# Five helper conversions moved into the feed-forward loop, and one scan product moved to another PSUM tile

## The chip, the cores and the metric

One Trainium2 chip, eight cores, each running the same program on its own slice of the tokens. The metric is device microseconds of the slowest core. The engines: PE (matmul) with PEld (its weight loads), DVE (vector), ACT (scalar activations), POOL and SP (which here mostly issue transfers, as ACT also does). Each engine works through its own instructions strictly in the order in which the program emitted them.

## What is computed

A macaron layer on x of shape (4, 4096, 2048): half a quantised feed-forward, a gated linear attention, half a feed-forward again.

```python
x = x + 0.5 * ffn(layernorm(x), gate_w, gate_scale, up_w, up_scale, down_w, down_scale)
x = x + attn(layernorm(x), Wq, Wk, Wog, Wig, Wo, g_norm_w)
x = x + 0.5 * ffn(layernorm(x), ...)              # same weights

# ffn: weights are 8-bit, w = (wq - 128) * scale;  down(silu(gate(x)) * up(x)), inner width 8192
# attn: q = softmax(x Wq^T), k = sigmoid(x Wk^T), v = x, gf = log_sigmoid(-k), one head of 128
#   scan over chunks: A = sum(q_i k_j exp(B_i - B_j)), lower triangle
#                     o = A v + (q exp(B)) S ;  S = S exp(B_last) + (k exp(B_last - B))^T v
#   o = rmsnorm(o) * silu(o Wog^T + x Wig^T) ;  return o Wo^T
```

## The kernel before

Each core owns 2048 tokens and recomputes 256 tokens ahead of them, so the first half works on TT = 2304 tokens (18 tiles of 128), the last feed-forward on 2048. The stages follow one another with a barrier between them: layernorm with transposes and gate/up (`ffn_gu`), down (`ffn_down`), layernorm with the q, k and Wig projections, the scan, the gated output with Wog and Wo, and the second feed-forward.

**Order and waits.** There is no scheduler. `Em.op` and `Em.dma` emit each instruction on its engine at the place where the Python code stands, ahead of it the waits that `dep_wait` works out from buffer objects: a reader waits for the last writer of every `Buf` it reads, a writer for the last writer and all readers of every `Buf` it writes. A `Buf` is a whole tile, not a part of one. The position of an engine's own waits holds back everything emitted later for that engine.

**`ffn_gu`.** Gate and up weights come as 128 blocks of 8 bits (k = 0..127; block k belongs to inner block ib = k // 2). `loadconv(k)` loads block k on SP's queue (`wraw`, two buffers, L374) and converts it on ACT to bf16 (`wbf`, ten buffers, L375). The first WARM = 5 inner blocks (k = 0..9) are held at once and run in a warm-up loop over token groups of 512 (the last of 256), interleaved with the layernorm of these tokens. Then `loadconv(10)` is emitted and the main loop runs ib = 5..63: for each k it emits `loadconv(k+1)`, the matmuls of block k over all 2304 tokens (L127), and their evacuations (ACT silu L405 for gate, DVE product L411 for up), and after each ib a store of the result `hsb` to `h4s` on POOL's queue.

**`auxconv(i)`** (first feed-forward only) turns one of the 48 blocks of Wog, Wig and Wo from fp32 to bf16 in DRAM for later stages: a 1 MB load on SP's queue into `caf`, an ACT copy to `cab` (L391), a 512 KB store on POOL's queue to `wbfa`. `caf` and `cab` have one buffer each, so the load of call i+1 waits for the ACT copy of call i, and the ACT copy for the store before it. Calls 0 to 4 stand in the short loop over `ibw` after the warm-up, ahead of `loadconv(10)`; calls 5 to 47 stand at the end of ib = 5..47; for ib above 47 the call does nothing.

**The scan** runs over 18 tiles p. For an own tile, `math_a(p)` sets up the two score blocks: DVE memset L878; PE product L880 (previous tile's keys with this tile's queries) into `pAT`; DVE copy L884 of it into `PB[:, 768:896]`; PE products L887 and L890 of this tile's own scores, again into `pAT`; DVE masks L893 and L896 into `PB[.., 640:768]`. `math_b(p)` makes the output (PE L918, L922, L926 into `pO`), `prep_a/b1(p+2)` prepare a later tile, `math_m(p)` updates the state: PE L955 into `pM` and then into `pO`, DVE L964 and L969. All parts of tile `PB` are one `Buf` (`BPB`); the instruction after the copy is

```python
em.op("pe", lambda t: t.matmul(
    pAT[0:64, :], PB[:, 256:320], PB[:, 0:128],
    start=True, stop=True), reads=[BPB], writes=[b_pAT])
```

Of the kernel before, what the change touches and what calls it, by code (L numbers as in the profile page):

```python
# [166 lines left out]
def build_program(T_OWN, T_PRE, stop=99, scan_stop=99):  # L167
# [35 lines left out]
    with ExitStack() as ctx:  # L203
# [123 lines left out]
        def drain(gen):  # L327
            if gen is not None:
                for _ in gen:
                    pass  # L330

        def ffn_gu(al, xnT, bxnT, TT_loc, first_call, ln_gen=None):
            tgs = tgroups(TT_loc)
            with ExitStack() as ps:
# [34 lines left out]
                def loadconv(k):  # L369
                    ib, wi = k // 2, k % 2  # L370
                    raw = wsrc["g" if wi == 0 else "u"][0]
                    WB, BWB = s_wbf[k % 10], b_wbf[k % 10]
                    WR, BWR = s_wraw[k % 2], b_wraw[k % 2]
                    em.dma("dS", WR[:, :], raw[ib], writes=[BWR])  # L374
                    em.op("act", lambda a: a.activation(  # L375
                        WB[:, :], WR[:, :], AF.Copy, bias=-128.0),
                        reads=[BWR], writes=[BWB])

                def auxconv(ib):
                    sl = ib % 2  # L380
                    if ib < len(aconv):
                        wi2, cb, src_ap = aconv[ib]
                        if wi2 < 2:
                            em.dma("dS",
                                   s_af[sl][:, :].rearrange(
                                       "p (d c) -> p d c", d=NH),
                                   src_ap, writes=[b_af[sl]])
                        else:
                            em.dma("dS", s_af[sl][:, :], src_ap,
                                   writes=[b_af[sl]])  # L390
                        em.op("act", lambda a, sl=sl: a.activation(  # L391
                            s_ab[sl][:, :], s_af[sl][:, :], AF.Copy),
                            reads=[b_af[sl]], writes=[b_ab[sl]])
                        em.dma("dP", dwbfa[wi2, cb], s_ab[sl][:, :],
                               reads=[b_ab[sl]])

                WARM = 5
# [19 lines left out]
                for (o, wd) in tgs:  # L417
                    drive(ln_gen, lnd, (o + wd + 127) // 128)
                    for kw in range(2 * WARM):
                        ibw, wiw = kw // 2, kw % 2  # L420
# [3 lines left out]
                        else:  # L424
# [3 lines left out]
                               for hc in range(NH)]  # L428
                        em.mm_plan([(pbuf, mms,
                                     bxnT[o // 128:(o + wd + 127) // 128])],  # L430
                                   reads=[BWB])
                        step_evac(ibw, wiw, o, wd, pap, pbuf)
                for ibw in range(WARM):
                    HT, BHT = s_h[ibw % 5], b_h[ibw % 5]
                    em.dma("dV",
                           dh4[0:TT_loc // 128, ibw, :, :]
                           .rearrange("s p t -> p s t"),
                           HT[:, :].rearrange("p (s t) -> p s t", t=128),
                           reads=[BHT])
                    if first_call:  # L440
                        auxconv(ibw)
                drain(ln_gen)
                if 2 * WARM < 2 * NI:
                    loadconv(2 * WARM)
# [1 line left out]
                for ib in range(WARM, NI):  # L446
                    for wi, w in enumerate(("g", "u")):
                        k = ib * 2 + wi
                        WB, BWB = s_wbf[k % 10], b_wbf[k % 10]
                        if 2 * WARM + 1 <= k + 1 < 2 * NI:  # L450
                            loadconv(k + 1)
                        def pslice(o, wdth):
                            if o < 2048:
                                return pG[:, o:o + wdth], b_pG[o // 512]
                            return pG2[wi][:, 0:wdth], b_pG2[wi]
                        plan = []
                        for (o, wd) in tgs:
                            pap, pbuf = pslice(o, wd)
                            mms = [(pap, WB[:, hc * 128:(hc + 1) * 128],
                                    xnT[:, hc * TT_loc + o: hc * TT_loc + o + wd])  # L460
                                   for hc in range(NH)]
                            plan.append((pbuf, mms,
                                         bxnT[o // 128:(o + wd + 127) // 128]))
                        em.mm_plan(plan, reads=[BWB])
                        if w == "g":
                            for (o, wd) in tgs:
                                pap, pbuf = pslice(o, wd)
                                step_evac(ib, 0, o, wd, pap, pbuf)
                        else:
                            for (o, wd) in tgs:  # L470
                                pap, pbuf = pslice(o, wd)
                                step_evac(ib, 1, o, wd, pap, pbuf)
                            HT, BHT = s_h[ib % 5], b_h[ib % 5]
                            em.dma("dV",
                                   dh4[0:TT_loc // 128, ib, :, :]
                                   .rearrange("s p t -> p s t"),
                                   HT[:, :].rearrange("p (s t) -> p s t", t=128),
                                   reads=[BHT])
                            if first_call:
                                auxconv(ib)  # L480
            em.barrier()

        def ffn_down(al, TT_loc, first_call, res_srcs, dst, scale_half):
# [114 lines left out]
        with ExitStack() as ph:  # L598
# [18 lines left out]
            with ExitStack() as ps:  # L617
# [27 lines left out]
                for wi, wsrc_ap in enumerate((dwq, dwk)):  # L645
                    w3 = wsrc_ap.rearrange("(h p) d -> p h d", p=128)
                    for part in range(2):
# [5 lines left out]
                               writes=[b_wqk])  # L653
# [88 lines left out]
                for ng, (o, wd) in enumerate(groups):  # L742
# [5 lines left out]
                        reads=[pbuf], writes=[b_kf])  # L748
# [19 lines left out]
            with ExitStack() as ps:  # L768
# [21 lines left out]
                pM = a2(nc.psum_tensor("pMs", [128, 1024], F32))  # L790
                b_pM = Buf("pM", excl=True)
                pAT = a2(nc.psum_tensor("pATs", [128, 128], F32))
                b_pAT = Buf("pAT", excl=True)
# [76 lines left out]
                def math_a(p):  # L870
                    pi = p % 3
                    own = p >= nPre
                    if not own:
                        return
                    PB, BPB = s_pb[pi], b_pb[pi]
                    PBv, BPBv = s_pb[(p - 1) % 3], b_pb[(p - 1) % 3]
                    if True:
                        em.op("dve", lambda v: v.memset(  # L878
                            PB[64:128, 640:704], 0.0), writes=[BPB])
                        em.op("pe", lambda t: t.matmul(  # L880
                            pAT[:, :], PBv[:, 384:512], PB[:, 128:256],
                            start=True, stop=True), reads=[BPBv, BPB],
                            writes=[b_pAT])
                        em.op("dve", lambda v: v.tensor_copy(  # L884
                            PB[:, 768:896], pAT[:, :]),
                            reads=[b_pAT], writes=[BPB])
                        em.op("pe", lambda t: t.matmul(  # L887
                            pAT[0:64, :], PB[:, 256:320], PB[:, 0:128],
                            start=True, stop=True), reads=[BPB], writes=[b_pAT])
                        em.op("pe", lambda t: t.matmul(  # L890
                            pAT[64:128, 64:128], PB[:, 320:384], PB[:, 64:128],
                            start=True, stop=True), reads=[BPB], writes=[b_pAT])
                        em.op("dve", lambda v: v.tensor_tensor(  # L893
                            PB[0:64, 640:768], pAT[0:64, :], s_umask[0:64, :],
                            ALU.min), reads=[b_pAT, b_c], writes=[BPB])
                        em.op("dve", lambda v: v.tensor_tensor(  # L896
                            PB[64:128, 704:768], pAT[64:128, 64:128],
                            s_umask[64:128, 64:128], ALU.min),
                            reads=[b_pAT, b_c], writes=[BPB])
# [98 lines left out]
                for po in range(nTo):  # L998
# [7 lines left out]
                    for dvc in range(NH):  # L1006
# [9 lines left out]
                        reads=[bpR, b_c], writes=[b_rr])  # L1016
# [3 lines left out]
                        reads=[b_rr], writes=[b_rr])  # L1020
# [8 lines left out]
            for cc in range(NH):  # L1029
                em.dma("dV", s_wo[:, cc * H:(cc + 1) * H], dwbfa[2, cc],  # L1030
                       writes=[b_wo])
            with ExitStack() as ps:
# [4 lines left out]
                for (o, wd) in tgroups(T_OWN):  # L1037
# [3 lines left out]
                        writes=[b_pGo[0]])  # L1041
                    em.op("dve", lambda v, o=o, wd=wd: v.tensor_copy(
                        s_rb[:, o:o + wd], pGo[:, 0:wd]),
                        reads=[b_pGo[0]], writes=[b_rb])
# [20 lines left out]
                for c in range(T_OWN // SW):  # L1065
                    for cb in range(NH):
# [3 lines left out]
                        for g2 in range(SW // 512):  # L1070
# [3 lines left out]
                                   writes=[b_gwi[slw]])  # L1074
                        g0 = (2 * cb) % 4
                        for g2 in range(SW // 512):
# [14 lines left out]
                              reads=gbk + [b_gwi[slw]],  # L1091
                              writes=[b_gof])
                        em.op("act", lambda a: a.activation(
                            s_sg[:, 0:SW], s_gof[:, 0:SW], AF.Silu),
                            reads=[b_gof], writes=[b_sg])
# [8 lines left out]
                              reads=[b_o, b_rb, b_c], writes=[b_gof])  # L1104
# [3 lines left out]
                            reads=[b_gof, b_sg], writes=[b_yb])  # L1108
                    for sub in range(SW // 128):
# [3 lines left out]
                               writes=[b_xr2])  # L1113
                        for half in range(2):
                            bk = [b_pGo[2 * half], b_pGo[2 * half + 1]]
                            em.dep_wait("pe", [b_yb, b_wo], bk)
                            for cc in range(NH):
                                for tg in range(2):
# [18 lines left out]
                                  reads=bk + [b_xr2], writes=[b_xo2])  # L1137
# [89 lines left out]
```

How the kernel before makes its waits and increments, by code:

```python
    def _wait(self, ename, sem_name, val):  # L56
        if val <= 0:
            return
        w = self.waited[ename]
        if w.get(sem_name, 0) >= val:
            return
        self.eng[ename].wait_ge(self.sem[sem_name], val)
        w[sem_name] = val
# [19 lines left out]
    def _finish(self, ins, sem_name, inc, reads, writes):  # L83
        ins.then_inc(self.sem[sem_name], inc)
        self.cnt[sem_name] += inc
        tag = (sem_name, self.cnt[sem_name])
        for b in writes:
            b.last_w = tag
            b.readers = []
        for b in reads:
            b.readers.append(tag)
        return ins
```

## Time and profile before

| | us |
|---|---|
| median of the two timed runs | 8311.7 |
| the two runs | 7706.65 and 8916.75 |
| the profiled execution | 7704.35 |
| its span on the slowest core (core 0) | 7702.9 |
| spans of the eight cores | 7679.1 to 7702.9 |
| TensorE busy on core 0 | 6659.5 |

The span runs from the first to the last instruction of a core. A line number is that of the kernel before; L127 is the matmul in the helper `mm_plan` and L113 the DMA in the helper `dma`, so for these the tile names tell which work it is (`caf<-wog` is the load of `auxconv`, `wraw<-wg` or `wraw<-wu` that of `loadconv`). "issue" is time in which an engine waited for nothing that the profile shows.

### The profile page before, as it was taken

Reading aid. Unit: us, or ns where it says so; the run is one execution under the profiler, and the core shown is the slowest. Engines: PE = TensorE matmul, PEld = TensorE weight load, DVE = VectorE, ACT = ScalarE, POOL = GpSimd, SP = SyncE. Lnnn points to the kernel's source line nnn. Section 1 sums busy time; section 2 is a strip of 40 time slices with the busy share of each in tenths; the row PEclk is TensorE's granted clock in tenths of the full one; section 3 lists DMA queues with packets and bytes.
Section 4 is the critical chain, followed back from the end, with each engine's and each line's share of the span. In section 5 each row is a group of like instructions: output and inputs, shape, how many; then the busy total and the mean of one; then the engine's idle time right before and its main releaser. Section 6 shows DMA issues by size and latency. Waiting matters only on the chain.

```text
span 7702.9 us, 80492 instructions; the slowest of 8 cores (7679.1 to 7702.9 us)
## 1 busy us (share of the span) xinstructions
PE 6659.5 (86%) x32377; PEld 3177.3 (41%) x32377; DVE 1124.1 (15%) x1524; ACT 1560.7 (20%) x1534; POOL 281.1 (4%) x366
## 2 busy tenths in 40 slices
PE   3569999999996998975666995589999999889899
PEld 1235555555542443432334442244444444334344
DVE  2211111111110000012133332211111111000000
ACT  2222222222212011002223002222222222210200
POOL 0000000000000000000000000000000000000000
PEclk9889999999998999986877997799999999999999
DMA  2133333222115444442221432111111111144444
GB/s 69 49 104 85 91 86 87 88 85 57 35 31 141 115 119 117 115 126 100 100 69 59 136 124 100 55 39 39 39 39 39 39 39 39 57 129 115 124 114 107
DMA packets 743465, 635.59 MB, mean 83 GB/s; under 512 B 581952, under 2 KB 623040, under 8 KB 730048
## 3 DMA queue, kind: packets, MB, share of 16 engines
q10 hardware_dynamic: 590208, 257.98, 13.0%
q1 hardware_dynamic: 102304, 196.28, 8.4%
q0 software_dynamic: 50592, 176.18, 7.7%
q8 instruction: 267, 4.37, 0.2%
q14 instruction: 94, 0.77, 0.0%
HBM read 464.69 MB, written 166.72 MB: 82 GB/s over the span
## 4 chain that ended last, share of the span: by engine, by line
PE 84%; DVE 5%; ACT 5%; DMA 4%; issue 3%; DVEq 0%; ACTq 0%; SPq 0%; POOL 0%; POOLq 0%
PE pG L127 49%; PE pD L547 24%; PE pWg L127 3%; PE pGo L1119 3%; ACT wdsb L526 2%; PE pGo L127 2%; DVE lnst L261 1%; DMA gwi<-gwig 1%; DVE lnxn L287 1%; PE pT L297 1%; PE pKq L127 1%; DVE s_S L964 1%; ACT silu L405 0%; DVE hsb L411 0%; DMA caf<-wog 0%
## 5 line engine op out<-in xcount | busy, mean ns | idle before, releaser
L127 PE MATMUL pG<-xn1T,wbf 128*128 128x512 bf16 (+1 forms) x10240 | 2009.5, 359 | 96.2 <-ACT wbf L375 47.2
L547 PE MATMUL pD<-wdsb,hts 128*128 128x512 bf16 x8704 | 1888.4, 380 | 209.9 <-DMA hts<-h4s 209.9
L127 PE MATMUL pG<-xn3T,wbf 128*128 128x512 bf16 x8192 | 1792.8, 382 | 47.9 <-ACT silu L405 23.7
L127 PEld LDWEIGHTS pG<-xn1T,wbf 128*128 128x128 bf16 x10240 | 1001.9, 98 | 1102.9 <-issue 127.1
L547 PEld LDWEIGHTS pD<-wdsb,hts 128*128 128x128 bf16 x8704 | 853.6, 98 | 1244.5 <-issue 223.8
L127 PEld LDWEIGHTS pG<-xn3T,wbf 128*128 128x128 bf16 x8192 | 803.2, 98 | 1036.6 <-issue 90.1
L405 ACT ACTIVATE silu<-pG,s_gs 128x512 bf16<-128x512 f32 (+1 forms) x576 | 382.1, 663 | 2887.9 <-PE pG L127 2887.8
L411 DVE SCALAR_TENSOR_TENSOR hsb<-pG,s_us,silu 128x512 bf16<-128x512 f32 (+1 forms) x576 | 415.2, 721 | 3529.7 <-PE pG L127 3524.0
L375 ACT ACTIVATE wbf<-wraw 128x2048 bf16<-128x2048 uint8 x256 | 478.1, 1899 | 138.6 <-DMA wraw<-wg 135.2
L297 PE MATMUL pT<-s_ident,lnxn 128*128 128x128 bf16 x832 | 97.0, 309 | 469.0 <-DVE lnxn L287 469.0
L526 ACT ACTIVATE wdsb<-wdu 128x8192 bf16<-128x8192 uint8 x32 | 222.1, 7016 | 966.8 <-issue 906.1
L562 DVE TENSOR_TENSOR t<-pD,dsbl 128x1024 f32<-128x1024 f32 x68 | 83.3, 1224 | 1919.2 <-PE pD L547 1919.2
L113 POOL DMA_DIRECT2D h4s<-hsb x128 | 153.2, 1197 | 4098.0 <-DVE hsb L411 4068.3
L297 PEld LDWEIGHTS pT<-s_ident,lnxn 128*128 128x128 bf16 x832 | 84.6, 144 | 484.0 <-issue 484.0
L1119 PE MATMUL pGo<-s_wo,s_yb 128*128 128x512 bf16 x1024 | 224.4, 383 | 15.7 <-DVE s_yb L1105 15.7
L127 PE MATMUL pGo<-s_o,s_wb 128*128 128x512 bf16 x1024 | 226.3, 383 | 10.0 <-DVE s_gof L1087 9.0
L127 PE MATMUL pWg<-xn2T,wigb 128*128 128x512 bf16 x1024 | 226.1, 384 | 0.0
L263 ACT ACTIVATE lnxn<-lnx 128x2048 bf16<-128x2048 f32 x52 | 98.9, 1902 | 523.3 <-DMA lnx<-x1s 513.5
L1119 PEld LDWEIGHTS pGo<-s_wo,s_yb 128*128 128x128 bf16 x1024 | 100.7, 99 | 139.4 <-issue 21.1
L127 PEld LDWEIGHTS pGo<-s_o,s_wb 128*128 128x128 bf16 x1024 | 100.5, 99 | 136.7 <-issue 20.1
L127 PEld LDWEIGHTS pWg<-xn2T,wigb 128*128 128x128 bf16 x1024 | 101.2, 99 | 124.0 <-issue 6.3
L261 DVE TENSOR_REDUCE lnst<-lnx 128x1 f32<-128x2048 f32 x52 | 118.3, 2276 | 27.3 <-DMA lnx<-x1s 13.8
(109 smaller groups left out, 1567.9 us busy)
## 6 DMA issues: line engine op xcount, KB each, us to landing
hts<-h4s ACTq DMA_DIRECT2D x272, 512.0 KB, 4.1
h4s<-hsb POOLq DMA_DIRECT2D x64, 576.0 KB, 5.4
wraw<-wg SPq DMA_DIRECT2D x128, 256.0 KB, 2.7
wraw<-wu SPq DMA_DIRECT2D x128, 256.0 KB, 2.7
wdu<-wd SPq DMA_DIRECT2D x32, 1024.0 KB, 5.5
h4s<-hsb POOLq DMA_DIRECT2D x64, 512.0 KB, 4.8
wbfa<-cab POOLq DMA_DIRECT2D x48, 512.0 KB, 5.5
x1s<-xo POOLq DMA_DIRECT2D x36, 512.0 KB, 3.4
```

The costliest lines, as they stand in the source:

```text
L113: ins = self.eng[ename].dma_start(out_ap, in_ap)
L127: ins = self.nc.tensor.matmul(out_ap, l, r, start=(k == 0), stop=last)
L261: em.op("dve", lambda v: v.reduce_sum(st[:, 0:1], X[:, :], AX.X), reads=[BX], writes=[bst])
L263: em.op("act", lambda a: a.activation(XN[:, :], X[:, :], AF.Square, accum_out=st[:, 1:2]), reads=[BX], writes=[BXN, bsq])
L297: ins = nc.tensor.transpose(pT[half][:, hh * 128:(hh + 1) * 128], XN[:, hc * 128:(hc + 1) * 128], s_ident[:, :])
L375: em.op("act", lambda a: a.activation(WB[:, :], WR[:, :], AF.Copy, bias=-128.0), reads=[BWR], writes=[BWB])
L405: em.op("act", lambda a: a.activation(SL[:, o:o + wd], pap, AF.Silu, scale=scale2[:, ib:ib + 1]), reads=[pbuf, b_c], writes=[BSL])
L411: em.op("dve", lambda v: v.scalar_tensor_tensor(HT[:, o:o + wd], pap, scale2[:, ib:ib + 1], SL[:, o:o + wd], ALU.mult, ALU.mult), reads=[p ...
L526: em.op("act", lambda a, c8=c8: a.activation(s_wd[:, c8 * 8 * HH:(c8 + 1) * 8 * HH], s_wdu8[c8 % 2][:, :], AF.Copy, bias=-128.0), reads=[b ...
L547: last_ins = nc.tensor.matmul(pD[sl][:, tg * 512:(tg + 1) * 512], HB[:, il * 128:(il + 1) * 128], s_wd[:, ic * HH + tg * 512: ic * HH + (t ...
L562: em.op("dve", lambda v, sl=sl, half=half: v.tensor_tensor(s_t1[sl][:, :], pD[sl][:, :], s_dsb[:, half * HH:(half + 1) * HH], ALU.mult), r ...
L1119: ins = nc.tensor.matmul(pGo[:, half * 1024 + tg * 512: half * 1024 + (tg + 1) * 512], s_yb[:, cc * SW + sub * 128: cc * SW + sub * 128 + ...
```

## The change

Two independent edits. In `ffn_gu` the five `auxconv` calls between the warm-up and `loadconv(10)` are dropped, and the call in the main loop is shifted by five, so that calls 0 to 47 now stand at the end of ib = 5..52. In `math_a` the product L880 and its copy L884 use the first 128 columns of `pM` in place of `pAT`.

```diff
                            HT[:, :].rearrange("p (s t) -> p s t", t=128),
                            reads=[BHT])
-                    if first_call:
-                        auxconv(ibw)
                 drain(ln_gen)
                 if 2 * WARM < 2 * NI:
                     loadconv(2 * WARM)
...
                             if first_call:
-                                auxconv(ib)
+                                auxconv(ib - WARM)
             em.barrier()
...
                         em.op("pe", lambda t: t.matmul(
-                            pAT[:, :], PBv[:, 384:512], PB[:, 128:256],
+                            pM[:, 0:128], PBv[:, 384:512], PB[:, 128:256],
                             start=True, stop=True), reads=[BPBv, BPB],
-                            writes=[b_pAT])
+                            writes=[b_pM])
                         em.op("dve", lambda v: v.tensor_copy(
-                            PB[:, 768:896], pAT[:, :]),
-                            reads=[b_pAT], writes=[BPB])
+                            PB[:, 768:896], pM[:, 0:128]),
+                            reads=[b_pM], writes=[BPB])
```

## Rows read from the trace of the kernel before

**Rows 1.** The page: span, TensorE's busy time, and the last chain's shares by engine.

```profile
span 7702.9 us, 80492 instructions; the slowest of 8 cores (7679.1 to 7702.9 us)
...
PE 6659.5 (86%) x32377; PEld 3177.3 (41%) x32377; DVE 1124.1 (15%) x1524; ACT 1560.7 (20%) x1534; POOL 281.1 (4%) x366
...
PE 84%; DVE 5%; ACT 5%; DMA 4%; issue 3%; DVEq 0%; ACTq 0%; SPq 0%; POOL 0%; POOLq 0%
```

**Rows 2.** Chain that ended last, 407 to 468 us: start us, us, what.

```profile
407.27 12.40 PE pG L127 x112
...
420.13 1.91 ACT cab L391
...
422.17 8.23 DMA caf<-wog
...
455.20 3.25 SPq L113
...
458.55 7.57 DMA wraw<-wu
...
466.55 1.90 ACT wbf L375
```

**Rows 3.** Timeline, warm-up's end: start us, us, engine, line, operation [idle before <-releaser].

```profile
37.57 417.53 SPq L113 DMA_DIRECT2D caf<-wog  x5
...
419.76 0.47 ACT L405 ACTIVATE silu<-pG,s_gs 128x256 bf16<-128x256 f32 x1 [3.02 <-PE pG L127]
...
468.59 61.72 PE L127 MATMUL pG<-xn1T,wbf 128*128 128x512 bf16 x298 [47.18 <-ACT wbf L375]
```

**Rows 4.** Timeline of the second feed-forward, where its warm-up ends.

```profile
5068.48 3.70 ACT L375 ACTIVATE wbf<-wraw 128x2048 bf16<-128x2048 uint8 x2
...
5068.73 11.60 PE L127 MATMUL pG<-xn3T,wbf 128*128 128x512 bf16 x53 [0.93 <-ACT silu L405]
```

**Rows 5.** TensorE alone by stretch: window, busy us (instructions), granted clock, DMA share, GB/s.

```profile
407.00:421.40 14.40, 14.15 (x129) 1.00 0.19 42
...
468.50:480.00 11.50, 11.41 (x42) 0.79 0.58 175
```

**Rows 6.** All engines by stretch: window, PE, PEld, DVE, ACT, POOL busy; clock, DMA.

```profile
500.00:1770.00 1270.00, 1270.00 (x6535) 639.17 (x6533) 141.73 (x204) 353.30 (x328) 72.86 (x82) 1.00 0.30 87
...
1717.30:1748.40 31.10, 31.10 (x162) 15.62 (x161) 3.48 (x5) 8.62 (x8) 1.75 (x3) 1.00 0.29 87
...
2246.25:2277.37 31.12, 31.12 (x161) 15.67 (x160) 3.49 (x5) 6.82 (x7) 1.22 (x1) 1.00 0.09 20
```

**Rows 7.** Timeline of the start, and one transfer group: engine queue, count, KB, median us.

```profile
40.41 0.34 ACTq L113 DMA_DIRECT2D lnx<-x_pre  x1
...
49.24 0.69 DVE L309 COPY xn1T<-pT 128x1024 bf16<-128x1024 bf16 x1 [2.38 <-ACT xn1T L303]
50.25 2.29 DVE L261 TENSOR_REDUCE lnst<-lnx 128x1 f32<-128x2048 f32 x1 [0.31 <-DMA lnx<-x_pre]
...
lnx<-x_own ACTq DMA_DIRECT2D x16, 1024.0 KB, 4.9
```

**Rows 8.** Timeline of one pass of the scan, its `math_a`.

```profile
4071.36 0.11 DVE L878 MEMSET s_pb<- 64x64 bf16 x1
...
4071.62 0.27 PE L880 MATMUL pATs<-s_pb 128*128 128x128 bf16 x1 [4.26 <-DVE s_pb L878]
4072.06 0.29 DVE L884 CAST s_pb<-pATs 128x128 bf16<-128x128 f32 x1 [0.59 <-PE pATs L880]
...
4072.60 0.29 PE L887 MATMUL pATs<-s_pb 128*64 128x128 bf16 x1 [0.72 <-DVE s_pb L884]
```

**Rows 9.** Waits in the scan, 3950 to 4146: us in total, times, longest.

```profile
PE pATs L887 <- DVE s_pb L884: 11.5, 16, 0.7
```

## Prediction

> **What bounds the kernel now.** I read the page first: TensorE is busy 6659.5 us of a span of 7702.9, and the chain that ended last lies on PE for 84% [rows 1]. So an edit can pay in two ways only: by taking out time in which PE stands still on that chain, or by making PE's own work shorter. This change leaves PE's work as it is. I therefore looked in the chain of waits and in the timeline at the two places that are edited, and asked what PE waits for there.
>
> At the end of the warm-up of the first feed-forward the chain leaves PE and goes through the helper conversions [rows 2]: an ACT copy `cab`, a load `caf<-wog`, again a copy, and so on, then SP's issue of the next weights, the load `wraw<-wu`, the conversion `wbf`. The timeline gives the size: PE starts the first matmul of the main loop at 468.59 after 47.18 us of idling, and what released it is the conversion `wbf` [rows 3]. Only ACT, SP and the DMA engines work in the hole. The reader is to see an ordering fault there, not a shortage: SP issued the first `caf` load at 37.57 and then stood in its queue until 455 [rows 3], because the second load waits for an ACT copy that stands behind the whole warm-up. The weights of k = 10 were queued behind it.
>
> In the scan PE is far from full. One pass of `math_a` is a relay between DVE and PE [rows 8], with PE waiting 0.7 us per pass for the copy L884, 11.5 us over 16 passes [rows 9].
>
> **Edit 1a, the hole.** Removed there are five ACT copies, four `caf` loads on SP's queue (the first was issued at 37.57) and five stores on POOL's queue. What is late next? The matmuls of k = 10 need `wbf` 10, so block 10's 8-bit load and its ACT conversion. The load is now right behind the first ten on SP's queue, and its buffer is free once block 8 is converted, before ACT's queue gets past the ten conversions at 40.41 [rows 7], some 380 us ahead of need; likewise block 11. The conversion stands behind the last warm-up silu, which starts at 419.76 [rows 3]; directly behind it ACT now starts the `cab` copy, at 420.13 [rows 2]. I put the conversion in exactly that slot. It lasts 1.90 us [rows 2], so it ends at 422.03, and PE follows it at the distance it has now: the conversion starts at 466.55 and PE at 468.59, 2.04 us later [rows 2, 3]. PE starts at 420.13 + 2.04 = 422.17 and not at 468.59: **46.4 us** less. The last warm-up matmul ends at 468.59 - 47.18 = 421.41, so a hole of 0.76 us stays. The second feed-forward has this order already, with no helper calls, and there PE goes from warm-up to main loop without a hole: one run of 53 matmuls from 5068.73, while ACT makes two conversions from 5068.48 [rows 4]. There the last group has 512 tokens and covers the conversion; here it has 256 and covers it in part, which is the 0.76.
>
> **Edit 1b, the clock.** In the warm-up's last stretch PE has a granted clock of 1.00, that is 2.4 GHz. After the hole it has 0.79 over 11.5 us [rows 5]: part of the stretch at 1.2 GHz, until the work brings it back. At a mean of 0.79 the stretch does 9.1 us worth of full-speed work; **2.4 us** are lost and come back with the hole. Could the 0.76 us that stay cost the same? In the warm-up of the second feed-forward PE idles 0.93 us before the run at 5068.73, and that run's 53 matmuls take 11.60 us, 0.219 each [rows 4], no slower than in the main loop (31.12 us for about 161 records, with a clock of 1.00; 0.193 on average over wide and narrow ones) [rows 6]. 0.219 is a wide matmul at full clock, so I take nothing; the bound is again 2.4 us.
>
> **Edit 1c, where the five calls go.** They land at ib = 48..52, which had none. A call brings to one inner block a copy of 1.9 us on ACT, a 1 MB load on SP between two weight loads, and a store on POOL behind that of `hsb`. The price can be read off, since ib = 5..47 carry such a call now: a block with one fills a window of 31.10 us with PE busy for all of it, and one without fills 31.12 us [rows 6]; ACT works 8.62 and 6.82 us in them, DMA share is 0.29 and 0.09. PE covers both, so moving them costs 0. Without this cover it would be 5 x 1.9 = 9.5 us of ACT time. Behind the moved ACT copy stands only the conversion of the next block, due half an inner block later. The last call comes at ib = 52, 11 blocks or some 340 us ahead of the barrier, and `wbfa` is first read after it. The same edit shifts all helper loads by five blocks, also from ib = 5 on, where they stood already; nothing new there. POOL now sends the warm-up stores of `hsb` one after another, and the first of their buffers is written again only in the up half of ib = 5, over 15 us of PE work later [rows 6].
>
> The Trainium skill has a rule that speaks against this move: "DMA: Bandwidth & Descriptors", section "Issuing engines are not separate DMA queues", says that transfers of all issuing engines run on the same 16 engines and interleave, so the loads do compete with the weights. By that rule the weight loads of five blocks get slower; by the rows PE does not see it, and the sum stays.
>
> **Edit 1d, the start.** The first `caf` load leaves the start too, where it was issued at 37.57, 2.84 us before `lnx<-x_pre` [rows 3, 7]. That load was followed by the DVE reduction at 50.25, 9.8 us later, against 4.9 us for the same size elsewhere [rows 7]. With a faster load the DVE is next: its copy ends at 49.93, and the wait on the load was 0.31 us [rows 7]. So 0.3 us, and at most another 0.6 from the last 8-bit load beside it. I take 0.5; the bounds are 0 and 1.
>
> **Edit 2, the scan.** For what it looks to do: L887 no longer writes the tile that the copy L884 reads, so PE need not wait. But L887 also reads `BPB`, and the last writer of `BPB` is L884 itself, since the copy's target is a part of the same `PB`. `dep_wait` gives the same DVE count as before. The wait of 0.72 us [rows 8] stays with its full length. Other waits that move: L880 now has to follow `pM`'s last reader, L964 of the pass before, which on the DVE stands ahead of the memset L878 that L880 waits for anyhow [rows 8]; and its last writer, L955, which PE did before it idled 4.26 us [rows 8]. L887 loses its wait on PE's own L880. One short wait instruction more, one less. L955 of this pass now waits for L884, long past. I take 0. If the copy's wait were gone, L887 would start some 0.7 us earlier in each of 16 passes: 11.5 us [rows 9] is the lower bound; upward, one extra wait per pass of at most the 0.15 us that lie between the memset's end and L880 [rows 8], 2.4 us.
>
> Here the Trainium skill bears on it: "PSUM — Partial Sum Buffer", section "PSUM bank collisions raise a hardware error", says that the chip neither arbitrates nor stalls when two engines meet in a bank. By it another bank gives no time of itself, only through the semaphores; if there were such a stall, some of the 0.29 us of the copy could come back, at most 4.6 us in 16 passes by the copy's row.
>
> **Sum.** 46.4 + 2.4 + 0.5 + 0 = 49.3 us off the profiled execution's own 7704.35: 7655.0 us, a ratio of 0.9936. This execution agrees with the faster of the two timed runs (7706.65); the shown median of 8311.7 is the middle of that and 8916.75, and a run as long as the latter is not what I forecast. From 7706.65 the same sum gives 7657.
>
> **Rivals.**
> *The scan's wait goes as well* (a relay without the copy): 7655.0 - 11.5 = 7643.5. For it: the tile does change. Against: `BPB`.
> *Another wait takes the hole's place.* With the helper chain gone, the load or conversion of block 10 or 11, or an `hsb` store whose buffer is needed, could hold PE. One load at the 7.57 us of this stretch plus a conversion of 1.90 [rows 2] gives 9.5 us: 7664.5. Against it: block 10's buffer is free hundreds of us ahead.
> *The edit does nothing*, since the helper work is needed in the hole or is paid back at ib = 48..52 in full: 7704. Against it are the equal block times [rows 6].
> *Slower: the clock.* The main loop would go on without the rest of 47 us, and with all eight cores dense, the granted clock could fall. Its place is the stretch from 422 us on; it outweighs 49 us if PE's 6659.5 us become 0.74% longer, so at a mean clock lower by that; slower by 2% (154 us) asks for 3%. Against it: 1.00 throughout 1270 us of unbroken matmuls [rows 6].
>
> **From cases to numbers.** Forecast 0.80, scan too 0.05, another wait 0.07, nothing 0.04, clock 0.04. The likeliest gives 7655. The cores of one execution differ by 24 us [rows 1], and which is the slowest may change; with that, the 11.5 us of the scan below and the 9.5 us of another wait above, the range is 7630 to 7690. A measurement of this kernel can tell about 2% from no change, 154 us; all cases but part of the last stay inside. Within 2%: 0.94; faster 0.03; slower 0.03.
>
> **What would show it.** PE's idle time before the first 128x512 run after the warm-up should be 0.8 us, released by `wbf`, not 47; the granted clock in the 12 us after it 1.00; `cab` copies should run to ib = 52, about 1900 us; inner blocks 48 to 52 should stay at 31.1 us. In the scan PE's wait for L884 should still be 0.7 us per pass. I am wrong if PE waits again soon after 422, or if a stage not edited changes by more than a few us.

## Result

The changed kernel takes 0.9937 of the time before, with a 95% interval of 0.9922 to 0.9953. The forecast ratio was 0.9936. The five executions that enter this ratio took 7652.84 to 7659.42 us; the profiled one took 7655.55, with a span of 7654.1 on its slowest core (core 5), against the forecast 7655. The record lists one more execution, of 7677.63 us, which is not among the eleven timed ones.

| us | before | changed |
|---|---|---|
| median of all timed runs | 8091.53 (10) | 8178.01 (11) |
| profiled execution | 7704.35 | 7655.55 |
| spans of its eight cores | 7679.1 to 7702.9 | 7629.2 to 7654.1 |

The median cannot be understood without one more fact: in six of the eleven runs of the changed kernel the cores of one die (cores 0 to 3 or 4 to 7), or of both, had a granted TensorE clock of 0.80 to 0.87 in the mean instead of 0.93, and took 8160 to 8744 us where their die alone was affected, while the other die's cores stayed at 7629 to 7657, so that every ratio, span and row below is of cores at 0.93.

The page of the changed kernel, the lines that answer to [rows 1]:

```profile
span 7654.1 us, 80491 instructions; the slowest of 8 cores (7629.2 to 7654.1 us)
...
PE 6663.2 (87%) x32377; PEld 3180.3 (42%) x32377; DVE 1124.3 (15%) x1524; ACT 1560.6 (20%) x1534; POOL 281.2 (4%) x366
```

TensorE does the same 32377 matmuls in nearly the same time (6663.2 us, before 6659.5); the span is 48.8 us shorter. The timeline of core 5 where the warm-up ends, to set beside [rows 3] (start us, us, engine, line, operation, idle before and its releaser):

```profile
422.63 0.47 ACT L405 ACTIVATE silu<-pG,s_gs 128x256 bf16<-128x256 f32 x1 [3.02 <-PE pG L127]
423.01 3.70 ACT L375 ACTIVATE wbf<-wraw 128x2048 bf16<-128x2048 uint8 x2
...
425.05 35.17 PE L127 MATMUL pG<-xn1T,wbf 128*128 128x512 bf16 x178 [0.77 <-ACT wbf L375]
...
425.50 0.86 SPq L113 DMA_DIRECT2D caf<-wog  x1
...
443.10 1.90 ACT L391 ACTIVATE cab<-caf 128x2048 bf16<-128x2048 f32 x1
```

Behind the last silu ACT now makes the two conversions `wbf`, and PE has idled 0.77 us where it idled 47.18. On all eight cores this wait is 0.8 to 1.0 us; before it was 44.9 to 50.0, in the median 46.6. The first helper load follows when PE is already at work. By stretch of the same core (window, busy us and instructions of PE, PEld, DVE, ACT, POOL; granted clock, DMA share, GB/s):

```profile
425.05:436.55 11.50, 11.50 (x54) 5.25 (x55) 0.00 (x0) 3.72 (x4) 1.22 (x1) 1.00 0.83 216
...
500.00:1770.00 1270.00, 1270.00 (x6534) 639.25 (x6533) 142.92 (x205) 352.06 (x326) 73.11 (x82) 1.00 0.30 87
...
1870.00:1901.10 31.10, 31.10 (x162) 15.63 (x161) 3.48 (x5) 8.62 (x8) 1.78 (x2) 1.00 0.28 87
```

The clock behind the change-over is 1.00, not 0.79 as in [rows 5]; there are 54 matmuls in these 11.5 us and not 42. The last row is the length of one block, among the five that newly carry a helper call: PE is busy for all of it, as in [rows 6]. The scan, beside [rows 8]:

```profile
4013.76 0.11 DVE L876 MEMSET s_pb<- 64x64 bf16 x1
...
4014.12 0.27 PE L878 MATMUL pMs<-s_pb 128*128 128x128 bf16 x1 [4.37 <-DVE s_pb L876]
4014.56 0.29 DVE L882 CAST s_pb<-pMs 128x128 bf16<-128x128 f32 x1 [0.69 <-PE pMs L878]
...
4015.00 0.28 PE L885 MATMUL pATs<-s_pb 128*64 128x128 bf16 x1 [0.61 <-DVE s_pb L882]
```

The line numbers are lower by two. The second PE product (L885) still waits for the copy, 0.61 us and not 0.72; in exchange the first product comes 0.25 us after the memset's end and not 0.15. From the memset to the second product it is 1.24 us in both kernels.

To compare stages I took from both traces, for each of the eight cores, the first and last start of the matmuls of each tile; the numbers are medians over the cores, in us, with those of three experiments told below.

| stretch | before | changed | calls only (e1) | split (e4) | no memset (e9) |
|---|---|---|---|---|---|
| start to first `pG` matmul | 76.3 | 75.1 | 74.9 | 74.6 | 74.6 |
| first to last `pG` matmul, first feed-forward | 2230.1 | 2186.0 | 2182.2 | 2183.1 | 2183.8 |
| from there to first projection | 1163.0 | 1163.8 | 1160.4 | 1163.4 | 1162.4 |
| projections to first `pM` product | 464.5 | 463.6 | 463.6 | 463.1 | 464.3 |
| scan, first `pM` product to first `pGo` | 256.8 | 256.8 | 256.7 | 244.4 | 222.3 |
| gated output | 557.5 | 560.6 | 559.8 | 559.1 | 560.1 |
| second gate/up | 1942.5 | 1940.6 | 1938.2 | 1936.0 | 1937.5 |

The gain lies in one stage, the first feed-forward's gate/up. Single cores differ by up to 15 us in the long stages. What differs is the warm-up: from the first matmul of the main loop to the last `pG` matmul of the stage it is 1837.5 to 1838.8 us before, 1838.4 in the median, and 1835.8 to 1836.0 in the changed kernel, 1836.0 in the median.

### The profile page after: what moved, and what is told of

Its sections match the earlier page's. It is cut to its first block, busy times and chain, and to the rows that moved or that the text cites. A ratio compares the mean times of both kernels' runs of the same rounds, so it can differ in the third digit from the quotient of the medians.

```text
span 7654.1 us, 80491 instructions; the slowest of 8 cores (7629.2 to 7654.1 us)
## 1 busy us (share of the span) xinstructions
PE 6663.2 (87%) x32377; PEld 3180.3 (42%) x32377; DVE 1124.3 (15%) x1524; ACT 1560.6 (20%) x1534; POOL 281.2 (4%) x366
## 4 chain that ended last, share of the span: by engine, by line
PE 84%; DVE 5%; ACT 5%; DMA 3%; issue 3%; DVEq 0%; ACTq 0%; SPq 0%; POOL 0%; POOLq 0%
PE pG L127 50%; PE pD L545 24%; PE pGo L1117 3%; PE pWg L127 3%; ACT wdsb L524 2%; PE pGo L127 2%; DVE lnst L261 1%; DMA gwi<-gwig 1%; DVE lnxn L287 1%; PE pT L297 1%; PE pKq L127 1%; DVE s_S L962 1%; DMA wdu<-wd 0%; ACT silu L405 0%; DVE hsb L411 0%
## 5 line engine op out<-in xcount | busy, mean ns | idle before, releaser
L127 PE MATMUL pG<-xn3T,wbf 128*128 128x512 bf16 x8192 | 1791.8, 382 | 47.9 <-ACT silu L405 23.7
```

The costliest lines, as they stand in the source:

```text
L127: ins = self.nc.tensor.matmul(out_ap, l, r, start=(k == 0), stop=last)
```

## The experiments

**One edit at a time.** e1 has the two hunks of the diff in `ffn_gu` alone, e2 the one in `math_a`.

> Only the first edit: the helper calls moved, the scan as before. If the whole gain comes from the hole at the end of the warm-up (46 us, plus 2.4 us of low clock behind it), the ratio to the kernel before is 0.9937, PE's idle time before the first 128x512 run of the main loop is 0.8 us, and the scan's wait for L884 is 11.5 us in 16 passes as before. The rival, that the new PSUM tile carries part of the gain, expects up to 11.5 us less gain: 0.995.

Measured: ratio 0.9934, interval 0.9891 to 0.9977; PE's wait at the change-over 0.8 to 1.0 us on all cores; scan 256.7 us, and there (us in total, times, longest us)

```profile
PE pATs L885 <- DVE s_pb L882: 11.5, 16, 0.7
```

> Only the second edit: the product and its copy in pM, the helper calls as before. If the wait stays because L887 still reads the buffer object that the copy L884 writes, the ratio is 1.000: PE's wait for the copy gets shorter by one wait instruction (11.5 to 9.9 us in 16 passes, 0.10 each), its wait for the memset longer by the same (63.5 to 65.1). The rival, that the tile carries part of the gain, expects 7692 us, 0.9985.

Measured: no ratio, but spans of 7679.6 to 7697.0 us on cores 0 to 3, where the kernel before has 7679.1 to 7702.9. The hole is there with 45.8 to 48.5 us, the scan has 256.8, and its waits (core 2) are

```profile
PE pMs L880 <- DVE s_pb L878: 65.1, 15, 4.4
...
PE pATs L887 <- DVE s_pb L884: 9.9, 16, 0.7
```

1.6 us went from the one wait to the other. The first edit carries the whole gain, the second none.

**Is it the order, or the work?** e3 takes nothing out of the kernel before and moves one line:

```diff
+                loadconv(2 * WARM)
                 for ibw in range(WARM):
                     HT, BHT = s_h[ibw % 5], b_h[ibw % 5]
...
                 drain(ln_gen)
-                if 2 * WARM < 2 * NI:
-                    loadconv(2 * WARM)
```

> The kernel before with one line moved: the load and conversion of block 10 stand ahead of the five helper calls, not behind them; nothing is taken out. If the order on the ACT and SP queues makes the hole, it splits: 0.8 us before block 10 (PE at 422), then PE stands after block 10, at about 438, since block 11's load, its conversion and block 10's silu stand behind the five calls, until about 471: 33 us. Gain 13 us, 7691 us, ratio 0.998. The rival, that the helper work itself takes DMA or ACT time that PE must give up wherever it stands, expects one hole of 47 us moved and no gain.

The timeline of core 1:

```profile
423.97 15.72 PE L127 MATMUL pG<-xn1T,wbf 128*128 128x512 bf16 x80 [0.77 <-ACT wbf L375]
...
466.18 1.91 ACT L391 ACTIVATE cab<-caf 128x2048 bf16<-128x2048 f32 x1 [9.29 <-DMA caf<-wog]
468.00 1.89 ACT L375 ACTIVATE wbf<-wraw 128x2048 bf16<-128x2048 uint8 x1
...
469.80 3.58 ACT L405 ACTIVATE silu<-pG,s_gs 128x512 bf16<-128x512 f32 x5
...
470.61 5.61 PE L127 MATMUL pG<-xn1T,wbf 128*128 128x512 bf16 x15 [30.92 <-ACT silu L405]
```

PE runs block 10 and then stands for 30.92 us, until ACT gets past the five copies to block 11's conversion and to the silu of block 10. On cores 0 to 3 this second hole is 30.9 to 36.7 us, median 32.9, where 33 was expected. Their gate/up stage is 2217.9 us in the median against 2230.1: 12.2 us less, 13 expected. No ratio could be formed; the one execution with all cores at 0.93 took 7697.05 us, and the kernel before, in the same set, 7700.26 and 7705.78 (expected 7691). The helper transfers overlap PE's 15.7 us of work on block 10, about half of a 31.1 us block, without slowing it, so it is the order that costs.

**What one call costs there.** e5 has ten calls in the short loop, e6 one behind it, with the main loop's calls shifted to match. From the edit of e5:

```diff
                     if first_call:
-                        auxconv(ibw)
+                        auxconv(2 * ibw)
+                        auxconv(2 * ibw + 1)
```

> The kernel before with ten helper calls in the short loop after the warm-up in place of five (two per store of hsb); the main loop's calls follow on. If each call in that place costs PE one pass through load, copy and store of the single buffers, the hole grows by five passes of about 10 us, from 47 to 97 us, and the time to about 7755 us. If the hole were mostly the fixed start of the main loop, it would grow by the five ACT copies alone, 10 us.

> The changed kernel with call 0 left between the warm-up and block 10, calls 1 to 47 in the main loop. Its load is then issued about 38 us into the kernel again. The hole grows by one ACT copy, from 0.8 to 2.7 us; at the start the second layernorm tile may wait again for its load, by 0 to 1 us depending on the core. The time should be 2 to 4 us over the changed kernel's. It tells apart what one call costs where its load is early (1.9 us) from what each further call costs (10 us).

PE at the change-over, e5 (core 2) and e6 (core 4):

```profile
526.09 4.36 PE L127 MATMUL pG<-xn1T,wbf 128*128 128x512 bf16 x10 [98.98 <-ACT wbf L375]
```

```profile
425.41 104.96 PE L127 MATMUL pG<-xn1T,wbf 128*128 128x512 bf16 x523 [2.78 <-ACT wbf L375]
```

In the median over the cores the hole is 0.8 us with no call, 2.6 with one, 46.6 with five and 96.1 with ten (e5: cores 0 to 3). The first call costs 1.8 us, an ACT copy, as its load was made long before; each further one of the five costs (46.6 - 2.6) / 4 = 11.0, and each of the next five (96.1 - 46.6) / 5 = 9.9: a load, a copy and the way between them through the single buffer. e5's cores 0 to 3 end at 7727.6 to 7748.6 us; I expected about 7755. e6's slowest core has 7655.5 us, 1.4 above the changed kernel's, and 2 to 4 were expected; that is within what cores differ by.

**How much a main-loop block hides.** e7 and e8 put two and three calls at the end of each block, until all 48 are made:

```diff
                             if first_call:
-                                auxconv(ib - WARM)
+                                for q in range(2):
+                                    auxconv(2 * (ib - WARM) + q)
```

> The changed kernel with two helper calls at the end of each inner block from ib = 5 to 28, in place of one up to 52. The second call's load waits for the first call's copy, about 10 us, and behind it stands the next weight block, which has about 15 us (half an inner block). If the cover is that half block, PE stays busy in windows of 31.1 us and the time stays at 7655 us. If helper transfers cost PE by themselves, the windows get longer by some us each.

> The changed kernel with three helper calls at the end of each inner block from ib = 5 to 20. Two copies and two loads of about 10 us together now stand ahead of the next conversion: 20 to 25 us against a cover of some 15 us. PE should wait 5 to 10 us in each of these 16 blocks, 80 to 160 us in all, 7735 to 7815 us, with PE released by the conversion wbf. If the cover were a whole inner block or the loads overlapped, no wait would appear.

A window of 498 us, 16 blocks of e7, in e7 (core 5) and in e8 (core 1), PE's wait in e8 from 420 to 1260 us, and the stretch behind one of these waits (7.97 us before 719.75):

```profile
468.00:966.00 498.00, 498.00 (x2562) 250.53 (x2561) 55.78 (x80) 168.97 (x145) 36.95 (x48) 1.00 0.47 138
```

```profile
468.00:966.00 498.00, 399.37 (x1923) 193.05 (x1924) 41.85 (x60) 154.53 (x125) 34.62 (x49) 0.91 0.48 144
```

```profile
PE pG L127 <- ACT silu L405: 123.5, 16, 8.3
```

```profile
719.75:731.25 11.50, 11.50 (x45) 0.84 0.56 178
```

With two calls PE is busy for the whole window, at a DMA share of 0.47 in place of 0.30 [rows 6]; the main loop takes 1836.0 us, as in the changed kernel, and cores 4 to 7 have a median span of 7638.4 us. So doubled helper traffic costs PE nothing. With three, PE waits once in each of 16 blocks, 7.7 us in the mean, and the granted clock falls to 0.91; cores 0 to 3 end at 7796.6 us in the median, 155 above the 7641.5 of the same cores of the changed kernel. The main loop shows what this is made of: it takes 1992.9 us and not 1836.0, 156.9 more, of which 123.5 are the waits. The other 33.4, 2.1 for each wait, are matmuls at the lower clock: behind the wait shown there are 45 in 11.5 us at 0.84, where the changed kernel has 54 at 1.00. The expected releaser was `wbf`; it is the silu, which ACT makes behind that conversion. The cover ends between two and three calls.

**The scan's wait.** e4 gives the copy's target a buffer object of its own, in the changed kernel; e10 does so with the product left in `pAT`.

```diff
+                b_px = [Buf(uname("px")) for _ in range(3)]
...
                             PB[:, 768:896], pM[:, 0:128]),
-                            reads=[b_pM], writes=[BPB])
+                            reads=[b_pM], writes=[b_px[pi]])
...
-                            em.dep_wait("pe", [BPB, BV, BVv, bSB], [b_pO[hf]])
+                            em.dep_wait("pe", [BPB, b_px[pi], BV, BVv, bSB], [b_pO[hf]])
...
```

> The changed kernel, and in the scan the columns PB[:, 768:896] get a buffer object of their own, written by the copy and read by the output products of math_b. Now PE may start the own scores without the copy. If the joint buffer object was what kept the wait, PE's wait for the copy before these products goes from 9.9 us in 16 passes to 0, the DVE mask starts 0.9 us after the first product and not 1.7, and the pass gets 0.8 us shorter: 12 us, 7643 us, ratio to the kernel before 0.992. The rival, that the scan's passes are set by something beside this relay, expects the wait gone and the time as of the changed kernel, 0.9937.

> The split buffer objects with the product and its copy left in pAT, helper calls moved. Now the next product writes the tile that the copy reads. If both the tile and the buffer object have to be separate, the wait stays at 11.5 us in 16 passes and the scan at 256.8 us. If the joint object alone was the obstacle, the scan falls to 244 us as with pM.

One pass of e4 (core 7):

```profile
4004.85 0.11 DVE L877 MEMSET s_pb<- 64x64 bf16 x1
...
4005.22 0.27 PE L879 MATMUL pMs<-s_pb 128*128 128x128 bf16 x1 [4.37 <-DVE s_pb L877]
...
4005.41 0.32 PE L886 MATMUL pATs<-s_pb 128*64 128x128 bf16 x1
4005.59 0.29 DVE L883 CAST s_pb<-pMs 128x128 bf16<-128x128 f32 x1 [0.62 <-PE pMs L879]
```

L886 starts before the copy does, and waits for nothing. The scan is 244.4 us in the median and not 256.8, 12.4 less (15.0 on three cores). In e10 (core 5, what PE sat idle for ahead of L886) it still waits, and the scan has 257.1 us:

```profile
  DVE s_pb L883: 10.4, 16
```

So both are needed: another tile, because the next product writes `pAT`, and another buffer object, because it reads `PB`. Each alone changes nothing. e4's ratio is 0.9908, interval 0.9880 to 0.9937, some 22 us under the changed kernel with 12 to 15 in the scan. To see whether the other 7 to 10 are real both ran again:

> The changed kernel once more, on the same chip as the others of this set, to set the split version against it: ratio 0.9937 again, 7655 us; scan 256.8 us.

> The version with pM and split buffer objects once more. Its first timing was 22 us under the changed kernel's, while its scan was 12.4 to 15 us shorter. If the scan is all of it, it is 12 to 15 us under the changed kernel of this set, 0.9920; if something else was gained, 22 us again, 0.9908.

e11's profiled execution took 7657.87 us, with dies at 7638.0 and 7642.8 in the median; its scan has 256.8. e12's cores 0 to 3 have 7620.1, their scan 244.4. That is 18 to 23 us again, 12.4 of them in the scan. But these are single executions. All executions of a set, with the median span of each die at its kernel's usual clock (0.933 or more in the mean of four cores, 0.935 in e4 and e12), give less: e4's nine dies have 7623.6 us in the mean, and seven of e1, of the same set and different from the changed kernel only in the edit that costs and gives nothing, 7639.6; e12's five have 7623.4 and e11's four 7639.4. That is 16 us both times, of which the scan explains 12 to 15. The rest, 1 to 4 us, is no more than dies of one kernel differ by.

**A version that beats both.** In e4 the first of the three products, and with it the others, still waits 65.1 us in 15 passes for a memset that stands on the DVE behind the state update. Its columns are written by nothing else, so e9 clears them once for each of the three buffers:

```diff
                 em.op("dve", lambda v: v.memset(s_S[0][:, :], 0.0), writes=[b_S[0]])
+                for i3 in range(3):
+                    em.op("dve", lambda v, i3=i3: v.memset(
+                        s_pb[i3][64:128, 640:704], 0.0), writes=[b_pb[i3]])
...
-                        em.op("dve", lambda v: v.memset(
-                            PB[64:128, 640:704], 0.0), writes=[BPB])
```

> The kernel with the split buffer objects, and the memset of math_a is taken out of the loop: the columns it clears are written by nothing else, so each of the three PB buffers is cleared once ahead of the scan. The three products of math_a then wait for no DVE instruction behind the state update, and run beside it. If the relay of memset, product, copy, products and masks is what lengthens the pass, PE's waits of 65 us for the memset shrink, the masks follow the state update directly, and a pass loses 1.1 to 1.4 us more: the scan from 244 to about 224 us, time 7612 us, ratio to the kernel before 0.988. The rival, that the pass is set by the state update alone, expects 244 us unchanged.

One pass (core 7):

```profile
4000.61 0.22 PE L880 MATMUL pMs<-s_pb 128*128 128x128 bf16 x1 [1.21 <-DVE s_S L964]
...
4001.26 1.28 DVE L964 SCALAR_TENSOR_TENSOR s_S<-s_S,s_pr,pOs 128x1024 f32<-128x1024 f32 x1
...
4002.65 0.69 DVE L969 CAST s_Sb<-s_S 128x1024 bf16<-128x1024 f32 x1
4003.26 0.28 DVE L884 CAST s_pb<-pMs 128x128 bf16<-128x128 f32 x1
```

The products run while the DVE updates the state, and the copy follows the update directly. The wait left, 1.21 us, is for the DVE to have read `pM`. The scan takes 222.3 us, 34.5 less than before (224 expected), and the one execution with all cores at 0.93 or more 7614.12 us, 81 below the lowest of the kernel before in that set (7695.45). Five dies of e9 have a median span of 7604.5 us in the mean, 34.9 below e11's 7639.4: what the scan gives.

## Why the prediction was right or wrong

**The time, wrong; the ratio, right.** The step that failed stands at the end of the sum: "a run as long as the latter is not what I forecast". The median of the changed kernel lies among such runs, at 8178.01 us, and not in 7630 to 7690. I had two timed runs of one kernel before me, 7706.65 and 8916.75, 16% apart, and took the profiled execution's level for the level of the median, without giving the other a chance or room in the range. The change did not bring these runs: the kernel before has them too (median 8091.53 of ten), and inside such an execution the cores of the other die take the forecast time. What makes a die fall to the lower clock was not tried, and stays open. The forecast difference holds: 49.3 us by the sum, 7704.35 - 7655.55 = 48.8 measured between the profiled executions, 0.9936 against 0.9937. That it agrees to 0.5 us is luck in part: the two slowest cores are different ones, the cores of one execution differ by 24 us, and the medians of the eight spans (7695.9 and 7645.0) by 50.9.

**Edit 1a, right.** The hole that stays was to be 0.76 us and is 0.77. That `wbf` takes the slot of the first `cab` copy shows in the row at 423.01. In the median over cores it shrank by 45.8 us, where core 0 alone gave 46.4. e3 and e5 show the mechanism: order on ACT and SP, 10 to 11 us for each call that has to wait for its load.

**Edit 1b, right.** The clock behind the change-over is 1.00. The idle 0.77 us cost nothing: 54 matmuls in 11.5 us, 0.213 each, at a clock of 1.00. The size holds too: with the hole itself left out, the main loop takes 1836.0 us and not 1838.4, which is the 2.4 of the sum.

The stage should then have become 46.4 + 2.4 = 48.8 us shorter, and did by 44.1 in the median. The missing 4.7 are in the warm-up: from the first `pG` matmul to the group that starts its last run (before, core 0: 76.7 to 407.3) the median core took 330.5 us before and 335.2 in the changed kernel's profiled execution. In e1 the same edit meets a shorter warm-up and the stage is 47.9 shorter, and in e11, the changed kernel once more, it takes 2181.1 us and is 49.0 shorter. So this is not a price of the change.

**Edit 1c, right.** The row at 1870 us is its test, e7 a harder one, and the 1836.0 us of the main loop leave nothing for the five blocks to cost. The rule of the Trainium skill ("DMA: Bandwidth & Descriptors", section "Issuing engines are not separate DMA queues"), that transfers of all issuing engines share the same 16 DMA engines, agrees with the traces as far as they go: the DMA engines were busier (0.47 in e7), and PE noticed nothing as long as the weights came in time.

**Edit 1d, mis-sized at most, and not to be told apart.** I took 0.5 us for the start. In the changed kernel no core waits for `lnx<-x_pre` there, where six of eight did before: the slower of the first two `lnx` loads lands after 5.9 to 7.6 us, with the early `caf` load beside it after 8.3 to 10.5. But the first `pG` matmul comes 1.2 us earlier in the median, and e2, which still has the early `caf` load, has it at 74.8. The start differs as much between executions, and whether the faster load gives the 0.5 us back is not shown.

**Edit 2, right.** The copy's wait stayed, for the reason given (`BPB`): e10 and e4 tell the two conditions apart. The bound of 11.5 us was a little low: with both conditions met 12.4 came back. The extra wait instruction costs 0.10 us, under the bound of 0.15, and moved from L887 to L880, so nothing in sum. The Trainium skill's rule on the PSUM banks ("PSUM — Partial Sum Buffer", section "PSUM bank collisions raise a hardware error"), that engines which meet in a bank are not made to wait for each other, agrees as far as it can be seen: by e2 another bank without another dependence gave 0. No run lets two engines meet in a bank.

**The rivals.** "Another wait takes the hole's place" did not happen: behind the change-over no core of the changed kernel waits again in that stage. "The edit does nothing" neither, nor "the clock": 1.00 over the same 1270 us.

## What to carry to other kernels

On in-order queues, look for helper work emitted between two phases: beyond the first call it costs not its own length but the round trip through its buffers, times the calls, and behind it stands what the big engine needs next. Moving a tile takes out a wait only if no other object that the same instruction touches carries it, so list all reads and writes before counting on the gain. Where timed runs of one kernel lie 16% apart, forecast a ratio, and say of the time at which level it holds.

## What the runs showed of the hardware

**A short hole cost no clock, a longer one about 2 us, whatever its length.** With the hole itself left out, the main loop takes 1836.0 us behind holes of 0.8 and of 2.6 us (changed kernel, e6), 1838.4 behind 46.6 (before) and 1838.0 behind 96.1 (e5, cores 0 to 3); in e8 each wait of 7.7 us costs 2.1 on top. The stretches behind the holes of 2.78 us (e6, core 4) and 98.98 us (e5, core 2; window, busy us and matmuls, granted clock, DMA share, GB/s):

```profile
425.41:436.91 11.50, 11.45 (x53) 1.00 0.91 224
```

```profile
526.00:537.50 11.50, 11.41 (x44) 0.82 0.53 160
```

Behind the longer holes the stretch is in part at 1.2 GHz and in part at 2.4, behind the shorter ones all at 2.4. On cores at 0.93 no hole of the main loop, in any run, is between 2.8 and 7.0 us long.

**The warm-up comes in steps.** Its groups of sixteen matmuls are parted by waits of 0.9 to 2.2 us for the evacuations of the group before. The second group takes 3.61 us on core 0 of the kernel before and 5.30 us on core 5 of the changed kernel:

```profile
84.55 3.61 PE L127 MATMUL pG<-xn1T,wbf 128*128 128x512 bf16 x16 [2.21 <-ACT silu L405]
```

```profile
83.33 5.30 PE L127 MATMUL pG<-xn1T,wbf 128*128 128x512 bf16 x16 [2.21 <-ACT silu L405]
```

Same work, same wait before it; the granted clock over the group is 1.00 in the one and 0.68 in the other, so most of the 5.30 us passed at the lower level. The warm-up takes 329 to 338 us, from core to core, in every kernel here. This makes the cores of one execution differ by more than several of the effects studied, so stage lengths over eight cores say more than the slowest core's span.

**One wait instruction on PE costs 0.10 us** where it stands behind a wait that ends late: with one more on L880 and one less on L887 the waits before them went from 63.5 to 65.1 us (15 passes) and from 11.5 to 9.9 us (16), the same on all eight cores of e2.
